# One core, a gated feed-forward layer and an attention block over eight batches: a projection half moved between the last tiles of phase 1, a row maximum for each PSUM bank in batch 0, and three products without a reader in the steady batches

## The diff under test

Three edits. (1) Batch 0's query and key projection of half m=1 (`qk 1`), its splits and the DMAs that stack it leave half-step 0 of batch 0 for step 34 of phase 1 (with other PSUM banks and staging space); steps 35 and 36 each get six products without a reader; the wait for the last `xa_done` moves from the front of batch 0 to behind the excursion of its half-step 1; and the two `v` halves lie in half-steps 0 and 1. (2) In batch 0 each bank of a raw pair has its own maximum and its own semaphore, ScalarE issues four of the eight shift DMAs, and the products without a reader change in number (two in half-step 6, seven in half-step 20, three in the odd ones from 7 on as before). (3) In half-step 7 of each of batches 1 to 6 TensorE waits until the transposed bank `ab[1]` has been read and makes three products without a reader into it.

```diff
+        HALF_AT, HALF_BANK = B * T + DOWN - 1, (psum[3], psum[2])
+        DRAIN_FILL = 6
...
         def before_pe(pe, n):
...
+                if n == HALF_AT:
+                    if w == 0:
+                        pe.wait_ge(gelu_done, credited(gelu_done, 2 * B * T))
+                        pe.wait_ge(h_done, credited(h_done, 2 * B * T))
+                    qk_pe(pe, 0, 1, w, 1, HALF_BANK[w])
+            if n > HALF_AT:
+                drain_fill_pe(pe)
...
+        def drain_fill_pe(pe):
+            for i in range(DRAIN_FILL):
+                nc.tensor.matmul(psum[0][:], wo[0][:, i % GP, 0:P], wo[1][:, 0:2, :].rearrange("p g n -> p (g n)"),
+                                 start=(i == 0), stop=(i == DRAIN_FILL - 1))
...
+        def raw_half_pe(pe, b, g, e, half, n):
+            slot, qt = 2 * g + e // T, e % T
+            before = b * (RAWS * G) + RAWS * g + e
+            if half == 1 and e == 0 and g % 2 == 0:
+                pe.wait_ge(stacked[g // 2], (b + 1) * STACK)
+            if half == 1 and n > 0:
+                pe.wait_ge(raw_one_read, n)
+            else:
+                pe.wait_ge(raw_read, credited(raw_read, before))
+            rows = slice(64 * half, 64 * half + ROWS)
+            nc.tensor.matmul(raw_pair[:, half, :], q_stack[rows, slot, qt * P:(qt + 1) * P],
+                             k_stack[rows, slot, :], start=True, stop=True) \
+                .then_inc(raw_one_full if half == 1 else raw_full, 1)
+
+        def maximum_halves_dve(dve, b, g, e, n):
+            dve.wait_ge(raw_one_full, n + 1)
+            nc.vector.reduce_max(rowmax[:, e + RAWS:e + RAWS + 1], raw_pair[:, 1, :], AX.X).then_inc(raw_one_read, 1)
+            dve.wait_ge(raw_full, b * (RAWS * G) + (RAWS * g + e + 1))
+            nc.vector.reduce_max(rowmax[:, e:e + 1], raw_pair[:, 0, :], AX.X).then_inc(raw_read, 1)
...
+        def shift_sp(sp, b, g, blocks=P // 32):
             sp.wait_ge(shift_turned, b * G + (g + 1))
             for part in range(2):
+                for i in range(blocks):
+                    shift_dma(sp, g, part, i)
+
+        def shift_act(act, b, g):
+            act.wait_ge(shift_turned, b * G + (g + 1))
+            for part in range(2):
+                for i in range(P // 64, P // 32):
+                    shift_dma(act, g, part, i)
...
-            table[0] = [("qk", 1, 0), ("qk", 1, 1)]
-            table[1] = [("v", 0), ("v", 1)]
+            if ffn:
+                table[0] = [("qk", 1, 0), ("qk", 1, 1)]
+                table[1] = [("v", 0), ("v", 1)]
+            else:
+                table[0] = [("v", 0)]
+                table[1] = [("v", 1)]
...
-        FILL_FIRST, FILL_NEXT = 3, QK0_AT[1] + 2
+        LONG_FILLS = {6: 2, 20: 7}
+        FILL_FIRST, FILL_NEXT = 3, QK0_AT[1] + 1
...
+        def fill_behind_pe(pe, u, at):
+            pe.wait_ge(pair_free[1], credited(pair_free[1], u + at["xf"][1] + 1))
+            for i in range(FILL):
+                nc.tensor.matmul(ab[1][:], wo[0][:, i % GP, 0:P], wo[1][:, 0:2, :].rearrange("p g n -> p (g n)"),
+                                 start=(i == 0), stop=(i == FILL - 1))
...
         def pe_batch(pe, b, u, ffn, following):
             for h in range(HALVES):
-                excursion_pe(pe, b, h, following)
+                excursion_pe(pe, b, h, ffn, following)
+                if not ffn and h == 1:
+                    pe.wait_ge(xa_done, credited(xa_done, B * T))
...
-                if not ffn and not table[h] and h % 2 == 1:
-                    fill_pe(pe, h, u, at)
+                if not ffn and not table[h] and (h % 2 == 1 or h in LONG_FILLS):
+                    fill_pe(pe, h, u, at, LONG_FILLS.get(h, FILL))
+                if ffn and following and h == stages(following)["xf"] + 1:
+                    fill_behind_pe(pe, u, at)
...
+                if not ffn and h % RAWS == RAWS - 3:
+                    shift_act(act, *raw_at(b, h - 1 + AHEAD)[:2])
...
         def pe_before(pe):
-            pe.wait_ge(xa_done, credited(xa_done, B * T))
+            pe.wait_ge(pair_free[1], credited(pair_free[1], 2))
```

More of the change, by code:

```diff
@@ L192, in cond_seq_kernel @@
         raw_read = sem("raw_read")
+        raw_one_full = sem("raw_one_full")
+        raw_one_read = sem("raw_one_read")
         shift_high = sem("shift_high")
@@ L713, in before_act @@
                     qk_act(act, 0, w, 0, psum[6 + w])
+                if n == HALF_AT + w:
+                    act.wait_ge(stacked[0], STACK)
+                    qk_act(act, 1, w, 1, HALF_BANK[w], True)
             if n in (STACK_AT, STACK_AT + 1):
@@ L755, in before_dve @@
                     qk_dve(dve, 0, w, 0, psum[6 + w])
+                if n == HALF_AT + w:
+                    qk_dve(dve, 1, w, 2, HALF_BANK[w], True)
             for e in raws_before(n):
@@ L794, in cond_seq_kernel, with staging @@
         RESERVED = NH - 2
-        def staging(m, w):
-            if m == 0:
+        def staging(m, w, early=False):
+            if m == 0 or early:
                 return split[:, 2 + w, :], split[:, 6 + w, :]
@@ L814, in qk_pe, with qk_act, qk_dve, stack_dma @@
             last.then_inc(pair_full[w], 1)
-        def qk_act(act, m, w, use, bank=None):
+        def qk_act(act, m, w, use, bank=None, early=False):
             bank = ab[w] if bank is None else bank
             act.wait_ge(pair_full[w], use + 1)
-            nc.scalar.activation(staging(m, w)[0], bank[:], ACT.Copy, scale=SOFTMAX_SCALE if w == 0 else 1.0) \
+            nc.scalar.activation(staging(m, w, early)[0], bank[:], ACT.Copy, scale=SOFTMAX_SCALE if w == 0 else 1.0) \
                 .then_inc(qk_high, 1)
-        def qk_dve(dve, m, w, n, bank=None):
+        def qk_dve(dve, m, w, n, bank=None, early=False):
             bank = ab[w] if bank is None else bank
             dve.wait_ge(qk_high, n + w + 1)
-            high, low = staging(m, w)
+            high, low = staging(m, w, early)
             nc.vector.scalar_tensor_tensor(low, bank[:], SOFTMAX_SCALE if w == 0 else 1.0, high.bitcast(f32),
                                            ALU.mult, ALU.subtract).then_inc(pair_free[w], 1)
-        def stack_dma(eng, m, w, half, r):
+        def stack_dma(eng, m, w, half, r, early=False):
             part = ((0, 0, 1), (0, 1, 0))[w][r]
             eng.dma_start((q_stack, k_stack)[w][64 * half + r:64 * half + ROWS:ROWS // HD, G * m:G * m + G, :]
-                          .bitcast(f32), staging(m, w)[part][64 * half:64 * half + 64, :].bitcast(f32)) \
+                          .bitcast(f32), staging(m, w, early)[part][64 * half:64 * half + 64, :].bitcast(f32)) \
                 .then_inc(stacked[m], 16)
-        def stack_sp(sp, m, uses, scores=None, all_rows=False):
+        def stack_sp(sp, m, uses, scores=None, all_rows=False, early=False):
             for w in range(2):
@@ L844, in stack_sp @@
                     for half in range(2):
-                        stack_dma(sp, m, w, half, r)
+                        stack_dma(sp, m, w, half, r, early)
         def stack_act(act, m, half, use, scores=None):
@@ L906, in shift_dve, with shift_dma @@
             nc.vector.transpose(shift_rows[:], shift[:].bitcast(f32)).then_inc(shift_turned, 1)
-        def shift_sp(sp, b, g):
+        def shift_dma(eng, g, part, i):
+            row = ROWS + part
+            dst = q_stack[row:row + 65:64, 2 * g:2 * g + 2, :].rearrange("h s (q i r) -> h s q i r", q=T, r=32)
+            first = 32 * i + J * T * part
+            eng.dma_start(dst[:, :, :, i, :].bitcast(f32), shift_rows[first:first + J * T, :]) \
+                .then_inc(shift_loaded, 16)
+        def shift_sp(sp, b, g, blocks=P // 32):
             sp.wait_ge(shift_turned, b * G + (g + 1))
             for part in range(2):
[L912 to L917, removed]
+                for i in range(blocks):
[5 more added lines that the diff above has]
+                    shift_dma(act, g, part, i)
         def score_pe(pe, b, g, kt, j):
@@ L1233, in uses @@
         def uses(ffn, following):
-            order = ["qk1", "v"] + ["wo"] * ffn + ["qk0"] * (following > 0) + ["xf"] * ffn
+            order = ["qk1"] * ffn + ["v"] + ["wo"] * ffn + ["qk0"] * (following > 0) + ["xf"] * ffn
             at = {stage: (n, n) for n, stage in enumerate(order)}
@@ L1257, in fill_last_pe, with fill_pe @@
                                  start=(i == 0), stop=(i == LAST_FILL - 1))
-        def fill_pe(pe, h, u, at):
+        def fill_pe(pe, h, u, at, count):
             if h == FILL_FIRST:
@@ L1263, in fill_pe @@
                 pe.wait_ge(pair_free[0], credited(pair_free[0], u + at["qk0"][0] + 1))
-            for i in range(FILL):
+            for i in range(count):
                 nc.tensor.matmul(ab[0][:], wo[0][:, i % GP, 0:P], wo[1][:, 0:2, :].rearrange("p g n -> p (g n)"),
-                                 start=(i == 0), stop=(i == FILL - 1))
-        BEFORE = 1
+                                 start=(i == 0), stop=(i == count - 1))
+        BEFORE = 2
```

(28 more changed lines are left out.)

## What the kernel has to compute

```python
# x: (8, 512, 256), t: (8, 64); 16 heads of 16
def L0(x, t):
    scale = t @ norm_w.T + 1.0
    h = x * (scale[:, None, :] * rsqrt(mean(x * x, -1) + EPS))
    val, gate = split(h @ up_w.T, 2)                     # 2 x 1024
    hq = act_quant(val * gelu(gate))                     # 8 bits by row
    return hq @ weight_quant(down_w).T + x

def L1(x, t):
    a = ada_rmsnorm(x, t)
    q, k, v = (split_heads(a @ W.T) for W in (W_q, W_k, W_v))
    attn = softmax(q @ k.T / 4) @ v
    x = x + (t @ attn_alpha_w.T)[:, None, :] * (attn @ W_o.T)
    f = ada_rmsnorm(x, t)
    return x + (t @ ffn_alpha_w.T)[:, None, :] * ((silu(f @ gate_w.T) * (f @ hidden_w.T)) @ out_w.T + out_b)
```

## The kernel as it stood

| what | value |
|---|---|
| median of three runs | 1027.83 us |
| the profiled execution: its time / its span | 1027.61 us / 1025.8 us |
| TensorE, VectorE, ScalarE, GpSimd busy | 96%, 71%, 54%, 26% of the span |
| mean granted TensorE clock | 0.981 |
| granted clock in 245 to 255, 255 to 265, 265 to 275 us (end of phase 1, start of batch 0) | 0.77, 0.50, 0.88 |
| granted clock where half-steps 7 and 8 of batches 1 to 6 fall: 356 to 364; 441 to 456; 531 to 546 and 546 to 561; 636 to 651; 726 to 741; 816 to 831 us | 1.00; 0.89; 0.93 and 0.96; 0.89; 0.89; 0.89 |
| L894, the maximum over both banks | 256 times, 1223 ns each |
| L916, issue of eight shift DMAs by SyncE | 0.49 to 0.56 us each |
| L1265, three products without a reader | 0.9 us of the chain |

### Its profile

One profiled execution on the slowest core, in us unless ns is written; L12 is line 12 of the kernel. 1 busy time (PEld: TensorE's weight loads), 2 busy tenths in 40 slices (PEclk: granted clock), 3 DMA queues, 4 the chain that ended last, 5 costly groups with the idle time before them and its releaser, 6 DMA issues.

```text
span 1025.8 us, 17139 instructions
## 1 busy us (share of the span) xinstructions
PE 988.0 (96%) x5408; PEld 612.3 (60%) x5408; DVE 731.0 (71%) x1182; ACT 557.0 (54%) x1159; POOL 269.4 (26%) x258
## 2 busy tenths in 40 slices
PE   6999999997899999999999999999999999999988
PEld 4777777775533545655664565556456555645577
DVE  5888888997477777577767766876786777687233
ACT  5466555543555665466456546554664755465431
POOL 1265522221100133132123213222321232122142
PEclk9999999998799999999999999999999999999999
DMA  9545565443231122123021302302130212110000
GB/s 296 132 110 145 125 147 132 111 108 74 83 90 26 63 71 50 47 87 67 1 82 52 67 22 87 90 4 82 52 67 11 74 58 42 58 59 7 11 16 22
DMA packets 93717, 75.11 MB, mean 73 GB/s; under 512 B 44880, under 2 KB 79768, under 8 KB 93664
## 3 DMA queue, kind: packets, MB, share of 16 engines
q1 hardware_dynamic: 81632, 61.39, 22.0%
q10 hardware_dynamic: 12032, 13.06, 5.1%
HBM read 27.73 MB, written 12.61 MB: 39 GB/s over the span
## 4 chain that ended last, share of the span: by engine, by line
PE 86%; DVE 7%; issue 2%; DMA 2%; SPq 1%; ACT 1%; POOL 0%; ACTq 0%; DVEq 0%; POOLq 0%
PE bank L1135 20%; PE bank L363 13%; PE bank L946 12%; PE bank L927 11%; PE bank L1179 8%; PE raw_pair L886 6%; PE bank L812 5%; PE bank L862 2%; PE bank L1009 2%; PE bank L386 2%; DVE amax L445 2%; DVE rowmax L894 1%; DVE h L415 1%; SPq L916 1%; PE bank L394 1%
## 5 line engine op out<-in xcount | busy, mean ns | idle before, releaser
L894 DVE TENSOR_REDUCE rowmax<-raw_pair 128x2 f32<-128x1024 f32 x256 | 313.0, 1223 | 149.1 <-PE raw_pair L886 148.1
L935 ACT ACTIVATE probs<-bank 128x512 f32<-128x512 f32 x512 | 279.6, 596 | 187.7 <-PE bank L927 185.5
L363 PE MATMUL bank<-up_w,xs_part 128*128 128x512 f32 x768 | 193.7, 405 | 5.4 <-issue 4.1
L927 PE MATMUL bank<-q_stack,k_stack 50*128 50x512 f32 x512 | 193.7, 448 | 3.4 <-DMA q_stack<-shift_rows 2.0
L886 PE MATMUL raw_pair<-k_stack,q_stack 48*128 48x512 f32 x512 | 174.1, 456 | 5.5 <-DVE rowmax L894 5.1
L363 PEld LDWEIGHTS bank<-up_w,xs_part 128*128 128x128 f32 x768 | 143.6, 192 | 40.7 <-issue 7.5
L946 PE MATMUL bank<-probs,v_ext 128*17 128x512 f32 x1024 | 138.9, 615 | 1.2 <-ACT probs L935 1.2
L1165 POOL TENSOR_TENSOR hid<-scratch,hid 128x512 fp32r<-128x512 f32 x64 | 82.5, 1288 | 201.8 <-ACT hid L1161 201.8
L927 PEld LDWEIGHTS bank<-q_stack,k_stack 50*128 50x128 f32 x512 | 79.3, 185 | 85.6 <-issue 50.4
L1135 PE MATMUL bank<-xf_part,gate_w 128*128 128x512 f32 x384 | 109.2, 420 | 0.2
L1135 PEld LDWEIGHTS bank<-xf_part,gate_w 128*128 128x128 f32 x384 | 70.5, 195 | 61.5 <-issue 47.7
(11 more groups left out here) (144 smaller groups left out, 1115.1 us busy)
## 6 DMA issues: line engine op xcount, KB each, us to landing
q_stack<-split SPq DMA_DIRECT2D x48, 128.0 KB, 2.9
q_stack<-hid SPq DMA_DIRECT2D x48, 128.0 KB, 2.8
k_stack<-hid SPq DMA_DIRECT2D x48, 128.0 KB, 2.9
xk<-xT SPq DMA_DIRECT2D x32, 128.0 KB, 2.9
xt<-x_tok SPq DMA_DIRECT2D x32, 128.0 KB, 2.7
x_spill<-x1t ACTq DMA_DIRECT2D x32, 128.0 KB, 2.5
xa_spill<-xa ACTq DMA_DIRECT2D x32, 128.0 KB, 2.3
x_in<-xa_spill SPq DMA_DIRECT2D x8, 512.0 KB, 5.0
```

The source lines that it names most:

```text
L363: last = nc.tensor.matmul(bank[j][:], xs_part[a][:, m % 2, k, :], up_w[w][:, k, col + j * W:col + (j + 1) * W], start=(i == 0), stop=(i == ...
L894: nc.vector.reduce_max(rowmax[:, e:e + RAWS + 1:RAWS], raw_pair[:], AX.X).then_inc(raw_read, 1)
L927: nc.tensor.matmul(score_bank[c % 3][:], k_stack[rows, slot, kt * P:(kt + 1) * P], q_stack[rows, slot, :], start=True, stop=True).then_inc ...
L935: nc.scalar.activation(probs[:, (kt % 2) * J + j, :], score_bank[c % 3][:], ACT.Exp).then_inc(exp_done, 1)
```

## Timing with the edit

Change in run time: -1.6%.

The changed kernel takes 1011.32 us (median of four runs, 1009.50 to 1013.10) beside 1027.93 us for the kernel before (median of four as well): a ratio of 0.9837 (95% interval 0.9815 to 0.9858), 16.6 us less. The profiled execution has a span of 1009.0 us, 16.8 us less than before.

What follows compares the result with a forecast made beforehand. The prediction took TensorE, through its own work or its clock, to set the time. Gains of 6 us (start of batch 0), 4.5 (rest of batch 0) and 5 (steady batches) summed to 15.5 us, so 1012 us, range 1004 to 1020.

Steps and rivals of the forecast that it cites:

- The start of batch 0: Start of batch 0: twelve projection matmuls (5.3 us) and a 1.1 us wait leave TensorE's path, less a little: 6 us gained.
- as before: End of phase 1: the chain of VectorE, turning DMA, down product and norm stays, so phase 1 ends unchanged.
- The danger that the forecast named: Gap at the end of phase 1: the twelve matmuls fall to half clock and delay the last tile by 2 us.
- The rest of batch 0: Batch 0 from half-step 2: faster half-steps give 5 us, seven products in half-step 20 take back about 1: net 4 to 5.
- the new pace: Batch 0: with two single-bank maxima, VectorE's load and TensorE's work plus fills bind at about 1.9 us a half-step, from 2.1.
- the shift DMAs come earlier too: Batch 0: earlier shift DMAs, named beside the 5 us gain of the half-steps, with no size of their own.
- The steady batches: Half-step 8, five of six batches: clock dips of 1.65 us, together 8 us, less 2 us, weighted: about 5 us gained.
- fill most of that idle time: Steady batches: three products (0.65 us) fill most of TensorE's idle time for the maximum; the read-bank wait leaves about 0.4 us.
- The cost of 0.3 us a batch: Steady batches: the wait for the read bank and the products push the scores by about 0.3 us a batch.
- the weighting: Steady batches: a three-in-four chance that the dips go; 8 us less 2, weighted, taken as about 5 us.
- worst case of 1031 us: Whole kernel: last tile delayed 2 us, ScalarE's DMA issues 4 x 2 us, dips stay, fills add 2 us, maxima bring nothing.

## Review

### Why the prediction was right in its sum, and where its steps missed

The forecast was 1012 us (1004 to 1020) from a sum of 6 us at the start of batch 0, 4.5 us in the rest of it and 5 us in the steady batches; 1011.32 us was measured. The traces give 6.9, 5.1 and 5.1 us, and a phase 1 that was 0.3 us longer up to its last raw pair. The main cause in one sentence: TensorE sets the time of this kernel, and the change keeps its clock at the upper level in six places where it fell to 0.50 (the start of batch 0 and five of the steady batches) and frees it from the loop of raw pair and maximum in batch 0. Taken away alone, the three products of half-step 7 cost 6.7 us (1018.06 us) and the single-bank maxima 6.5 us (1017.85 us); these two make most of the 16.6 us. Neither is a clean price: single dips that come and go between executions lie in these times, and in the profiled execution without the single-bank maxima a dip of 1.7 us followed a stop for the maximum.

**The start of batch 0, forecast 6 us.** The step was that twelve projection matmuls (5.3 us at the lower clock) and a 1.1 us wait leave TensorE's path for a gap in which it idled 4 us, and that little is lost to ScalarE's table load. They left, and the term was slightly undersized: 6.9 us. Two things balance. The gain behind the first score was only 4.8 us, as the table load of 1.28 us and the first exponentials now come last. The Trainium skill, page "ScalarE: Activation LUTs", section "What ACT_TABLE_LOAD costs", gives about 1283 ns for such a load; the trace agrees with 1.28 us. On the other side phase 1's own end became 2.1 us shorter, not 1.1, because its last products run at full clock too (the down product 1.05 instead of 1.89 us). The forecast had left that chain "as before": this step was wrong, and it is what made up for the smaller gain behind it. With the projection put back alone the kernel took 1014.12 us, with the twelve products behind the last tiles left out alone 1013.77 us; by the traces the place is worth 4.0 us and the twelve products 1.6 us once the other is there, but by the times both intervals overlap that of the changed kernel. The danger that the forecast named, twelve matmuls that fall to half clock in the gap and delay the last tile, did not come in the changed kernel: they took 1.63 and 1.53 us and ended before the turned tile landed. It was overrated besides: in the trace without the twelve products behind the last tiles six of them did fall to the lower clock (2.76 us), and the down product still began 8.30 us behind the last raw pair, against 8.32.

**The rest of batch 0, forecast 4 to 5 us.** The loop of raw pair and 1.22 us maximum did set the pace: with one maximum put back alone, two half-steps take 4.16 us again and the kernel 1017.85 us. The mis-sized term is the new pace. The forecast took 1.9 us a half-step, bound by VectorE's load and TensorE's work, with no row for it; two half-steps take 3.37 to 3.56 us, not 3.8. Over all 26 half-steps that would be 8 to 10.5 us. It is not had everywhere: of the fifteen spaces between the values products of batch 0, eleven shrank by 0.39 to 0.81 us, 7.0 us together, and four grew, 1.7 us together: the one with the seven products in half-step 20 (4.22 to 5.21 us), the one with the projection for batch 1 (5.49 to 5.97), the one with the two products added in half-step 6 (4.71 to 4.81), and the last. So the forecast had too small a gain over too many half-steps, and the two errors nearly cancelled: 5.1 us by the starts in the two timelines. A step that missed is "the shift DMAs come earlier too", counted as a gain: with all eight put back on SyncE the kernel took 1011.01 us, the same. ScalarE's four issues, 0.5 to 0.7 us each, stand ahead of the next exponentials and cost what the earlier shift brings.

**The steady batches, forecast 5 us.** Here the sum came out and two steps of it were wrong. The forecast said that the products "fill most of that idle time" and leave 0.4 us. They do not: before, TensorE stopped 0.60 to 0.71 us for the maximum; now it stops 0.73 to 0.98 us for ScalarE's read of the bank, ahead of the products. Yet all dips are gone, and they come back in all six batches when the products are left out (1018.06 us) and also when only the wait stays (1017.36 us). A shorter stop is not the reason: with the wait alone a stop of 0.91 to 0.94 us was followed by a dip in each of batches 1 to 5, with the products one of 0.98 us in batch 6 was not. So at this place it is the products that count, and not the length of the stop. It is no rule for every stop: with one maximum put back in batch 0, a stop of 0.92 us was followed by a dip though three products without a reader came 0.65 us after its end. Why three products of 0.22 us are enough is not settled by these runs: the products with a reader that follow in the other kernels also keep TensorE busy, and the records do not tell what the clock's control sees. The cost of 0.3 us a batch came out as 0.29, in the one batch where it can be read. The sum over the stretch is 8.25 us of dips gone (0.55 of 15 us), less 1.7 us for six batches of products, less 1.65 us for a dip in the tail that the kernel before did not have there: 4.9 us by this count, 5.1 us by the starts in the two timelines. The other wrong step is the weighting: with three chances in four that 8 us go and 2 us paid either way, the forecast's own numbers give 4 us, not 5, and 6 us if the dips go. That 5 was measured is luck: the dips went, and a dip in the tail, which the forecast did not foresee, took part of it back. The forecast's worst case of 1031 us does not come out of its terms either: 12 us of losses less 6 us for the start of batch 0 give about 1034 us.

The Trainium skill, page "TensorE: Matmul & The Clock Gate", section "What's actually happening", says that the lower clock is the default and activity lifts it; the traces agree in what they show: with the projection put back, the clock rose while the products without a reader ran ahead of batch 0 (the first six took 2.76 us, the next six 1.64 us). Within a dip whole windows of a microsecond show 0.50, outside 1.00, and a value between them stands only in a window in which the clock changed.

### What to carry to other kernels

Where TensorE sets the time, look at the granted clock in windows of a microsecond or two behind every stop, even one of 0.7 us: a dip here cost 1.65 us where the products that prevented it cost 0.29 us of time, and a page that shows nines in every slice from the first steady batch on hid five of them. With one maximum over two PSUM banks TensorE had to wait for both banks; two maxima with a semaphore each cost VectorE a little more (2 x 0.68 instead of 1.22 us) and took 0.4 to 0.8 us off two half-steps, but nothing where TensorE's own work filled them. Moving DMA issues to an engine that feeds the bottleneck can cost what it brings; test it alone.

### What the runs showed of the hardware that was not expected

- The length of the stop alone does not decide whether a dip follows. Stops of 0.57 to 0.72 us (the kernel before and the products left out; in batch 6 another of 0.3 us lies just ahead) were followed by some 3 us at 0.50 in 11 of 12 batches, stops of 0.91 to 0.99 us (wait only) in 6 of 6; stops of 0.72 to 1.00 us with three products behind them, in five traces, in none of 30. In batch 0, with one maximum put back, a stop of 0.92 us was followed by a dip although three products came 0.65 us after its end.
- The same wait of 2.52 us in the tail was followed by 0.50 in the changed kernel and by 1.00 in the kernel before, where the work around it was the same and only its moment differed. Of the eight traces four have this dip, behind waits of 2.51 to 2.56 us in all of them. A single dip can so come or go with no difference in the code there, about 1.65 us at a time; only those that come in every batch are a difference between kernels.
- A DMA issue on ScalarE took 0.52 to 0.74 us in the middle of exponentials where one on SyncE took 0.49 to 0.59 (4.68 us for eight).
